# Two-layer graph network on one core: split products of h from chunk 2 on, and a last block joined on TensorE

## What was changed

It does four things. In the first block, h's products of chunks 2 and 3 use the split parts, so that adj_hi and adj_lo are made from chunk 2 on (they were from chunk 4); x2's stay plain for four chunks. The low parts x2_lo of group 0, h_lo of group 0 and x2_lo of group 1 come later in VectorE's program (the last two in the plan after chunks 5 and 7), and normalized groups rotate through three buffers. ScalarE reads a finished bank of the first pass once, into act_f32, makes act_hi from that, and TensorE waits for the first reading only. In the last block node_b + x0 is summed ahead, TensorE puts it into the output bank by a product with the identity and adds the result's turned-back tiles, and VectorE needs one operation for each half, max(bank, x0).

```diff
+X2_ORDER = (0, 2, 3, 1, 4, 5, 6, 7)
+H_LO_ORDER = (1, 2, 0, 3, 4, 5, 6, 7)
     PLAIN = 4
+    PLAIN_H = 2
-        normed_x = [normed, x0_new]
+        normed_x = [normed, x0_new, node_b_new]
 # SyncE, load_x2
-                    sp.wait_ge(x2_lo_ready, g - QUARTERS + 1)
+                    sp.wait_ge(x2_lo_ready, X2_ORDER.index(g - QUARTERS) + 1)
 # ScalarE, take_acc
-                take_act((acc_h, acc_x2)[br][:], br, ACT.Copy, scale=rows[:, D + br:D + br + 1])
+                nc.scalar.activation(act_f32[:, br, :], (acc_h, acc_x2)[br][:], ACT.Copy,
+                                     scale=rows[:, D + br:D + br + 1]).then_inc(act_f32_ready[br], 1)
+                sc.wait_ge(act_f32_ready[br], b * (LAYERS + 1) + 1)
+                nc.scalar.activation(act_hi[:, br, :], act_f32[:, br, :], ACT.Copy).then_inc(act_hi_ready[br], 1)
 # ScalarE, normalize_x
-                if g >= 2:
-                    sc.wait_ge(h_lo_ready, g - 1)
-                if 0 <= g - 2 < PLAIN * PER_CHUNK // TILES:
-                    sc.wait_ge(chunk_used, (g - 1) * TILES // PER_CHUNK)
+                old = g - len(normed_x)
+                if old >= 0:
+                    sc.wait_ge(h_lo_ready, H_LO_ORDER.index(old) + 1)
+                if 0 <= old < PLAIN_H * PER_CHUNK // TILES:
+                    sc.wait_ge(chunk_used, (old + 1) * TILES // PER_CHUNK)
 # ScalarE, order of the opening
-            work = plan([(4, lambda: x2_hi_part(2)), (4, lambda: h_hi_part(2)), (5, lambda: x2_hi_part(3)),
+            work = plan([(2, lambda: root(2, batch_tiles(2))), (3, lambda: x2_hi_part(2)), (4, lambda: h_hi_part(2)),
+                         (5, lambda: x2_hi_part(3)), (7, lambda: x2_hi_part(1)),
...
-            x2_hi_part(1)
             h_hi_part(1)
-            root(2, batch_tiles(2))
-            for c in range(PLAIN, CHUNKS):
-                adj_hi_part(0, c, held=c >= RING + PLAIN)
+            for c in range(PLAIN_H, CHUNKS):
+                adj_hi_part(0, c, held=c >= RING + PLAIN_H)
 # VectorE, order of the opening
-            work = plan([(4, lambda: x2_lo_part(2)), (4, lambda: h_lo_part(2)),
+            work = plan([(2, lambda: x_scale(2)), (3, lambda: x2_lo_part(2)),
+                         (4, lambda: h_lo_part(2)),
                          (4, lambda: x_halves(4)), (4, lambda: x_halves(5)), (5, lambda: x_moments(3)),
-                         (5, lambda: x2_lo_part(3)), (6, lambda: h_lo_part(3)), (6, lambda: x_scale(3)),
+                         (5, lambda: x2_lo_part(3)), (5, lambda: h_lo_part(0)), (7, lambda: x2_lo_part(1)), (6, lambda: h_lo_part(3)), (6, lambda: x_scale(3)),
...
             x_scale(0)
-            x2_lo_part(0)
             x_halves(1)
             x_moments(1)
+            x2_lo_part(0)
             x_scale(1)
-            h_lo_part(0)
-            x2_lo_part(1)
             x_halves(2)
             x_halves(3)
             x_moments(2)
             h_lo_part(1)
-            x_scale(2)
-            for c in range(PLAIN, CHUNKS):
-                adj_lo_part(0, c, held=c >= RING + PLAIN)
+            for c in range(PLAIN_H, CHUNKS):
+                adj_lo_part(0, c, held=c >= RING + PLAIN_H)
 # VectorE, last block: the sum ahead, and finish_half
+                    if b == BLOCKS - 1 and c == 5:
+                        nc.vector.tensor_tensor(node_b[:, t, :], node_b[:, t, :], x0[:, t, :],
+                                                ALU.add).then_inc(joined, 1)
-                nc.vector.tensor_tensor(biased_y[:, own, :],
+                nc.vector.tensor_tensor(out_buf[parity][:, own, :],
                                         out_acc[parity - half][:].rearrange("p (t d) -> p t d", t=TILES)[:, own, :],
-                                        node_b[:, t, :], ALU.add).then_inc(biased, 1)
-                nc.vector.scalar_tensor_tensor(out_buf[parity][:, own, :], biased_y[:, own, :], 0.0, x0[:, t, :],
-                                               ALU.max, ALU.add).then_inc(out_ready, 1)
+                                        x0[:, t, :], ALU.max).then_inc(out_ready, 1)
 # TensorE, first pass and opening
-                    pe.wait_ge(act_hi_ready[0], before * LAYERS + 1)
+                    pe.wait_ge(act_f32_ready[0], before * (LAYERS + 1) + 1)
                 for c in chunks:
-                    plain_h(c)
+                    if c < PLAIN_H:
+                        plain_h(c)
+                    else:
+                        pe.wait_ge(lo_ready, c + 1)
+                        first_block_h(c)
 # TensorE, end
+            pe.wait_ge(joined, 1)
+            for half in range(2):
+                pe.wait_ge(out_ready, BLOCKS - 1 + half)
+                nc.tensor.matmul(out_acc[1 - half][:, own.start * P:own.stop * P], ident[:],
+                                 node_b[:, (BLOCKS - 1) * TILES + own.start:(BLOCKS - 1) * TILES + own.stop, :],
+                                 start=True, stop=False)
             for half in range(2):
                 pe.wait_ge(accy_out, BLOCKS + half)
                 for j in range(half * TILES // 2, (half + 1) * TILES // 2):
-                    done = nc.tensor.transpose(out_acc[1 - half][:, cols], act_f32[:, 1, cols], ident[:])
+                    done = nc.tensor.matmul(out_acc[1 - half][:, cols], act_f32[:, 1, cols], ident[:], start=False,
+                                            stop=(j % 2 == 1))
```

More of the change, by code:

```diff
@@ L247, in two_layer_graph_kernel @@
         out_ready = sem("out_ready")
+        joined = sem("joined")
         out_stored = [sem(f"out_stored{n}") for n in range(2)]
@@ L508, in _ @@
             sc.wait_ge(consts, 3)
-            nc.scalar.activation(spare[:, 0:1], ln_eps[:], ACT.Sqrt).then_inc(hi_ready, PLAIN)
+            nc.scalar.activation(spare[:, 0:1], ln_eps[:], ACT.Sqrt).then_inc(hi_ready, PLAIN_H)
             def x2_hi_part(g):
@@ L521, in normalize_x @@
                 sc.wait_ge(shift_ready, BATCH_OF[g] + 1)
-                if g >= 2:
-                    sc.wait_ge(h_lo_ready, g - 1)
-                if 0 <= g - 2 < PLAIN * PER_CHUNK // TILES:
-                    sc.wait_ge(chunk_used, (g - 1) * TILES // PER_CHUNK)
+                old = g - len(normed_x)
[3 more added lines that the diff above has]
+                    sc.wait_ge(chunk_used, (old + 1) * TILES // PER_CHUNK)
                 for j in range(TILES):
                     col = slice(g * TILES + j, g * TILES + j + 1)
-                    done = nc.scalar.activation(normed_x[g % 2][:, j, :], x_tile(g * TILES + j), ACT.Relu,
+                    done = nc.scalar.activation(normed_x[g % len(normed_x)][:, j, :], x_tile(g * TILES + j), ACT.Relu,
                                                 bias=shift[:, col], scale=rstd[:, col])
@@ L539, in h_round @@
                 sc.wait_ge(normed_ready, g + 1)
-                nc.scalar.activation(h_hi[:, tiles_of(g), :], normed_x[g % 2][:], ACT.Copy).then_inc(h_hi_ready, 1)
+                nc.scalar.activation(h_hi[:, tiles_of(g), :], normed_x[g % len(normed_x)][:], ACT.Copy).then_inc(h_hi_ready, 1)
             def pair_hi_part(n):
@@ L781, in _ @@
             nc.vector.memset(spare[:, 5:6], 0.0).then_inc(y_ready, 1)
-            nc.vector.memset(spare[:, 6:7], 0.0).then_inc(lo_ready, PLAIN)
+            nc.vector.memset(spare[:, 6:7], 0.0).then_inc(lo_ready, PLAIN_H)
             for parity in range(2):
@@ L795, in x2_lo_part @@
             def x2_lo_part(g):
-                ve.wait_ge(x2_hi_ready, g + 1)
+                ve.wait_ge(x2_hi_ready, X2_ORDER.index(g) + 1)
                 nc.vector.tensor_tensor(x2_lo[:, tiles_of(g), :], x2_group(g), x2_hi[:, tiles_of(g), :].bitcast(F32),
@@ L814, in h_lo_part @@
                 ve.wait_ge(h_hi_ready, g + 1)
-                nc.vector.scalar_tensor_tensor(h_lo[:, tiles_of(g), :], normed_x[g % 2][:], 0.0,
+                nc.vector.scalar_tensor_tensor(h_lo[:, tiles_of(g), :], normed_x[g % len(normed_x)][:], 0.0,
                                                h_hi[:, tiles_of(g), :].bitcast(F32), ALU.max,
@@ L923, in second_pass_block @@
                         finish(b - 2, parity)
+                    if b == BLOCKS - 1 and c == 5:
+                        t = slice(b * TILES, (b + 1) * TILES)
+                        nc.vector.tensor_tensor(node_b[:, t, :], node_b[:, t, :], x0[:, t, :],
+                                                ALU.add).then_inc(joined, 1)
             for b in range(OPEN + 1, BLOCKS):
@@ L932, in finish_half @@
                 ve.wait_ge(back_done, b + 1 + half)
-                ve.wait_ge(out_ready, b + 1 + half)
-                nc.vector.tensor_tensor(biased_y[:, own, :],
+                ve.wait_ge(out_stored[parity], (b - parity) * 8 + 16)
+                nc.vector.tensor_tensor(out_buf[parity][:, own, :],
                                         out_acc[parity - half][:].rearrange("p (t d) -> p t d", t=TILES)[:, own, :],
-                                        node_b[:, t, :], ALU.add).then_inc(biased, 1)
```

(24 more changed lines are left out.)

## The computation

```python
h = maximum(layernorm(x), 0)
for g, W, b, e in ((h, W1, b1, eps1), (x2, W2, b2, eps2)):   # x, x2: 4096 x 128; adj: 4096 x 4096
    a = (adj @ g) * (2 + e)
    three times: a = relu(a @ W[i].T + b[i])
x = x + concat(a1, a2) @ Wm.T + bm
h = maximum(layernorm(x), 0)
node = h @ W1b                                  # 16 per row
y = sum over k of node[:, k] * (h @ W2b[k])
x = x + relu(adj @ y + node @ basis)
```

## Baseline

| what | value |
|---|---|
| median of 3 runs (lowest, highest) | 688.69 us (688.54, 689.23) |
| the profiled execution: its time, its span | 688.68 us, 687.0 us |
| PE (TensorE matmul) busy | 680.7 us, 99% |
| DVE (VectorE) busy | 556.9 us, 81% |
| ACT (ScalarE) busy | 390.8 us, 57% |
| chain that ended last | PE 98% |
| TensorE granted clock | 0.998 of full speed |
| DMA | 151.15 MB, mean 220 GB/s |

### One profiled run, no edit

One profiled execution on the slowest core, in us unless ns is written; L12 is line 12 of the kernel. 1 busy time (PEld: TensorE's weight loads), 2 busy tenths in 40 slices (PEclk: granted clock), 3 DMA queues, 4 the chain that ended last, 5 costly groups with the idle time before them and its releaser, 6 DMA issues.

```text
span 687.0 us, 9978 instructions
## 1 busy us (share of the span) xinstructions
PE 680.7 (99%) x3094; PEld 560.9 (82%) x3094; DVE 556.9 (81%) x1079; ACT 390.8 (57%) x536; POOL 13.8 (2%) x35
## 2 busy tenths in 40 slices
PE   8999999999999999999999999999999999999997
PEld 5788888888888888888888888888888888888885
DVE  6986679569866966886697679679988999999996
ACT  5887433641653364245427433753886767777774
POOL 0100000000000000000000000000001000000000
PEclk9999999999999999999999999999999999999999
DMA  8995443453345245434524543595689989999961
GB/s 331 397 368 180 164 150 116 165 179 115 122 154 182 92 153 161 144 120 155 183 95 149 171 146 111 176 295 170 218 318 413 336 308 326 412 409 410 409 265 31
DMA packets 47546, 151.15 MB, mean 220 GB/s; under 512 B 5104, under 2 KB 9360, under 8 KB 47520
## 3 DMA queue, kind: packets, MB, share of 16 engines
q1 hardware_dynamic: 46144, 146.56, 59.9%
q0 software_dynamic: 1376, 4.29, 1.7%
HBM read 144.54 MB, written 6.29 MB: 220 GB/s over the span
## 4 chain that ended last, share of the span: by engine, by line
PE 98%; DMA 1%; DVE 0%; ACT 0%; issue 0%; SPq 0%; ACTq 0%; DVEq 0%
PE bank L949 29%; PE bank L951 29%; PE bank L950 29%; PE bank L1005 2%; PE bank L1044 2%; PE bank L994 2%; PE bank L992 2%; PE bank L991 2%; PE bank L1019 1%; DMA adj_raw<-adj_t 1%; PE bank L1012 1%; PE bank L1106 0%; DVE node_b_new L934 0%; DVE normed L939 0%; ACT act_f L441 0%; ACT act_hi L443 0%
## 5 line engine op out<-in xcount | busy, mean ns | idle before, releaser
L651 DVE TENSOR_TENSOR adj_lo<-adj_raw,adj_hi 128x1024 fp32r<-128x1024 f32 x220 | 264.6, 1221 | 42.1 <-ACT adj_hi L427 39.2
L427 ACT ACTIVATE adj_hi<-adj_raw 128x1024 fp32r<-128x1024 f32 x188 | 198.0, 1063 | 156.2 <-PE bank L951 154.0
L949 PE MATMUL bank<-adj_hi,h_hi 128*128 128x512 f32 x504 | 199.3, 396 | 0.1
L951 PE MATMUL bank<-adj_hi,h_lo 128*128 128x512 f32 x504 | 196.3, 390 | 0.0
L950 PE MATMUL bank<-adj_lo,h_hi 128*128 128x512 f32 x504 | 196.2, 389 | 0.0
L951 PEld LDWEIGHTS bank<-adj_hi,h_lo 128*128 128x128 f32 x504 | 94.6, 188 | 20.0
L949 PEld LDWEIGHTS bank<-adj_hi,h_hi 128*128 128x128 f32 x504 | 94.7, 188 | 19.6 <-ACT act_hi L443 0.5
L950 PEld LDWEIGHTS bank<-adj_lo,h_hi 128*128 128x128 f32 x504 | 94.7, 188 | 18.5
L949 PE MATMUL bank<-adj_hi,x_hi 128*128 128x512 f32 x248 | 97.0, 391 | 0.0
L951 PE MATMUL bank<-adj_hi,x_lo 128*128 128x512 f32 x248 | 96.5, 389 | 0.0
L950 PE MATMUL bank<-adj_lo,x_hi 128*128 128x512 f32 x248 | 96.5, 389 | 0.0
(11 more groups left out here) (114 smaller groups left out, 572.5 us busy)
## 6 DMA issues: line engine op xcount, KB each, us to landing
adj_raw<-adj_t SPq DMA_DIRECT2D x224, 512.0 KB, 4.4
more_raw<-adj_t SPq DMA_DIRECT2D x32, 512.0 KB, 9.2
x_kept<-x_new POOLq DMA_DIRECT2D x8, 256.0 KB, 2.8
node_b_kept<-node_b_new POOLq DMA_DIRECT2D x8, 256.0 KB, 3.2
x<-x_kept SPq DMA_DIRECT2D x8, 256.0 KB, 4.0
node_b<-node_b_kept SPq DMA_DIRECT2D x8, 256.0 KB, 5.2
staged<-x SPq DMA_DIRECT2D x7, 256.0 KB, 10.1
y<-x SPq DMA_DIRECT2D x3, 512.0 KB, 11.3
```

The costliest lines, as they stand in the source:

```text
L427: nc.scalar.activation(adj_hi[:, c % RING, :], adj_raw[:, c % RAW_RING, :], ACT.Copy).then_inc(hi_ready, 1)
L651: nc.vector.tensor_tensor(adj_lo[:, c % RING, :], adj_raw[:, c % RAW_RING, :] if raw is None else raw, adj_hi[:, c % RING, :].bitcast(F32) ...
L949: nc.tensor.matmul(acc, hi, right_hi, start=start, stop=False)
L951: return nc.tensor.matmul(acc, lo, right_hi, start=False, stop=stop)
```

## Timing with the edit

Change in run time: +0.21%.

| | before | changed |
|---|---|---|
| median (lowest to highest), 14 runs each, same rounds | 689.19 us (688.54 to 689.52) | 690.49 us (690.27 to 690.64) |
| ratio to before, 95% interval | | 1.0021 (1.0013 to 1.0029) |
| profiled execution: time, span | 688.68, 687.0 us | 690.35, 688.7 us |
| chunk 10 taken by TensorE (first product of x2) | 36.79 us | 39.37 us |
| last product with the adjacency starts | 681.48 us | 683.69 us |

The account below looks back on a forecast made before the run. The prediction took TensorE, 99% busy, to bound the kernel. It summed 688.7 + 2.5 (opening) - 0.35 (first block's end) - 0.5 (the end) = 690.3 us, range 687.9 to 691.7.

Parts of the forecast that it names:

- two extra low parts of the adjacency: Opening: VectorE, nearly full, must also make adj_lo for chunks 2 and 3, 2 x 1.15 us, against 0.45 us of slack.
- the hold on group 3: Opening: h_lo of group 0 holds back ScalarE's normalizing of group 3; the 0.29 us wait grows to about 1.2.
- The products saved: Opening, TensorE: h's products for chunks 2 and 3 take 2.72 us split instead of 3.44 plain, 0.72 us less.
- The walk along the queues: Opening: low parts of chunks 6, 7, 9 late by 0.5 to 2 us, chunk 10's at 39.3; TensorE about 2.5 us later.
- The first block's end: TensorE's weight load no longer waits 0.50 us for the second reading of h's bank; about 0.35 us gained.
- The tail: Kernel's end: two VectorE operations of 0.43 us go, two half-hidden float32 products come; ends near 684.2, not 684.7, 0.5 us gained.
- The loads: Opening: loads from chunk 10 on queue behind x2_lo of group 1, near 30 us, and should still land in time.

## Looking back

### Why the prediction was right, and where its reason was not

The kernel was forecast at 690.3 us, 1.6 us slower than the 688.7 known then, and took 690.49 us, 1.3 us slower than the kernel before in the same rounds (689.19 us; ratio 1.0021, 1.0013 to 1.0029). It had given "slower by over 0.2%" the largest chance; the measured 0.21% lies at that border, with the interval on both sides of it.

- **The main cause.** VectorE makes h_lo of group 0 only after chunk 5. Group 3 uses the same buffer, so ScalarE waits 2.31 us to normalize it, VectorE then sits idle for 1.30 us (0.29 before), and every later low part of the opening is late: that of chunk 10 by 2.80 us, and TensorE takes the chunk 2.58 us later. By the rows 1.01 of the 2.80 us are this idle time, 0.60 the late h_lo itself, 0.60 x2_lo of group 1 (made after chunk 7), and 0.57 had arisen earlier, at h_lo of group 2. With a fourth buffer and nothing else changed, the kernel took 689.06 us, about 1.5 us less, and with that one h_lo put back early 688.67 us.
- **The step that failed.** The prediction led with another cause: that two extra low parts of the adjacency (chunks 2 and 3, 2 x 1.15 us) fill VectorE. It named the hold on group 3 too, with nearly the right size (1.2 us of idle time, measured 1.30), but second. Without these two low parts the kernel took 690.24 us, the same as with them: VectorE's time came back as idle time. With chunks 2 and 3 plain again and only the order and the third buffer kept, it still took 689.55 us, against 688.13 with the whole opening undone. By the medians about 1.4 us of the loss are the order's and about 0.7 us the split's (688.87 us with the split and the old order); the intervals of these ratios are 0.6 us to either side, and the traces give 1.9 and 1.1 us for the two alone and 2.6 for both, so that the split is the lesser part in either is what holds.
- **The products saved.** The forecast took 0.72 us less of TensorE's time for h's products with the two chunks, 3.44 us plain against 2.72 split. It read the 3.44 as the distance to the next chunk's row, which is 3.03 us (16.33 to 19.36); it is the distance of the plain rows from each other (12.89 to 16.33), and the second product of that next chunk (20.00, less one pitch of 0.227) gives it too, so the size stands. By the last of them, started at 19.11 us, that had come in but for a wait at chunk 3; but TensorE then waited at chunks 4 and 5 for low parts, and took chunk 5 at 22.87 us, before at 22.53. With the split and the old order the kernel took 688.87 us, 0.74 us more than with no split. In the changed kernel two engines carry the split's cost within 0.2 us of each other: VectorE comes to h_lo of group 2 at 19.45 us without idle time, and ScalarE, with two more high parts of 1.04 us to make, has the high part ready only at 19.21. In the old order the rows name VectorE: it starts h_lo of group 2 at 20.13 us, though ScalarE was ready by 19.70, against 18.58 us and 0.79 us of idle time with the whole opening undone. There the cause that the prediction named may be at work, for the smaller part of the loss. Both were read from rows: no run took the high parts away by themselves, or the low parts in the old order.
- **The walk along the queues.** It put chunk 10's low part at about 39.3 us (it ended at 39.14, its start at 37.92 and 1.22) and TensorE's delay at 2.5 us (2.58). The low parts of chunks 6, 7 and 9 were put 0.5 to 2 us late; they were 1.16, 2.17 and 2.79 us late. So the walk was too early by up to 0.8 us at chunk 9 and put about another 1 us between chunks 9 and 10, which the rows do not show (2.79 and 2.80). TensorE did not wait at chunk 10 at all: its last wait was for chunk 9's low part, which ended at 36.41, and it took that chunk at 36.47 instead of 34.07. The walk had the right kinds of waits in it, the hold on group 3 too; that its end came out within 0.2 us is in part luck.
- **The first block's end.** Forecast 0.35 us gained; the gap of 0.38 us is gone, in the changed kernel and in all six variants of it: from chunk 10's take to the last adjacency product each needs 644.27 to 644.38 us, before 644.69. With the opening undone this and the tail's gain make 688.13 us against 688.93 (ratio 0.9990, 0.9981 to 0.9999).
- **The tail.** Forecast 0.5 us gained, from the two operations off VectorE less the identity's products. From the last adjacency product to VectorE's end it went from 3.22 to 2.61 us, 0.6 us.
- **The loads.** The load of x2's group 5, and chunk 10 behind it, were issued at 30.55 us instead of 18.28. They were expected to land in time. ScalarE did wait for them (0.69 us for x2 of group 5 in the changed kernel), but the time shows nothing of it: with x2_lo of group 1 and the loads left late and only h_lo of group 0 early, the kernel took 688.67 us, no slower than with the split and all three low parts at their old places (688.87 us).

Sum, by these measurements: 1.4 (order) + 0.7 (split) - 0.4 - 0.6 = 1.1 us, beside the measured 1.3, whose interval is 0.9 to 2.0 (0.0013 and 0.0029 of 689.19).

### What to carry to other kernels

When work is moved later, ask what its input buffer holds up: the 0.6 us of a late low part cost little by itself, the wait of the engine that refills that buffer cost about 1.5 us, and one more buffer cured it. A busy share does not tell whose work binds; take the suspected work out before blaming it, as here 2.3 us of VectorE's, without which the kernel took 690.24 us against 690.49. And say in which order of the work that was tried: a second engine stood only 0.2 us behind. A faster form of a product is worth its gain only where its operands are early: here 0.72 us of TensorE's time was bought with about 2 us on each of two engines, and VectorE had been feeding TensorE with under half a microsecond to spare.

### What the runs showed that was not expected

VectorE is busy for more than nine tenths of the opening (24.20 of 26.40 us from 12.9 to 39.3 us, changed kernel). Taking two of its operations of 1.22 us out of that stretch left all its rows from h_lo of group 2 to chunk 10's low part within 0.03 us of where they were, since ScalarE's high part of group 2 was not ready sooner (that execution had ScalarE 0.22 us later, so up to 0.2 us may be hidden in this). And a queue of loads held for 12 us (18.28 to 30.55) left no mark on the time: from 20 to 40 us the DMA engines moved 247 GB/s instead of 397, and from 40 to 60 us 402 instead of 307.
